# A cross attention on halves of the array, and an expert stage with operands split in high and low parts

**Profiler page.** One profiled execution on the slowest core, in us unless ns is written; L12 is line 12 of the kernel. 1 busy time (PEld: TensorE's weight loads), 2 busy tenths in 40 slices (PEclk: granted clock), 3 DMA queues, 4 the chain that ended last, 5 costly groups with the idle time before them and its releaser, 6 DMA issues. The chain is left out here.

```text
span 3413.7 us, 62807 instructions
## 1 busy us (share of the span) xinstructions
PE 2894.4 (85%) x20071; PEld 2352.8 (69%) x20071; DVE 2002.1 (59%) x4263; ACT 1689.1 (49%) x3898; POOL 1123.7 (33%) x1053
## 2 busy tenths in 40 slices
PE   5999999663299999489999999997768968887998
PEld 3999998552166666377878787886357726766887
DVE  2565564565633333367676676765288648855776
ACT  3666665431022222166666666675467546743332
POOL 2111111102133333245454544431077517730110
PEclk8999999885599999799999999999889989997999
DMA  1111110001266666321111111110000000000001
GB/s 51 31 34 34 31 34 23 14 2 40 73 199 200 198 200 197 139 65 53 58 56 56 57 54 57 54 50 15 19 1 1 1 0 1 1 1 24 23 23 34
DMA packets 114918, 187.88 MB, mean 55 GB/s; under 512 B 21282, under 2 KB 75876, under 8 KB 114164
## 3 DMA queue, kind: packets, MB, share of 16 engines
q1 hardware_dynamic: 95458, 129.27, 12.0%
q0 software_dynamic: 15360, 48.25, 5.1%
q10 hardware_dynamic: 3986, 8.83, 0.7%
HBM read 147.53 MB, written 38.70 MB: 55 GB/s over the span
## 5 line engine op out<-in xcount | busy, mean ns | idle before, releaser
L2605 POOL TENSOR_TENSOR mamba_scan_inp<-mamba_dtu,mamba_scan_b_all 128x512 f32<-128x512 f32 x256 | 319.8, 1273 | 104.2 <-ACT mamba_scan_b_all L2622 50.9
L2730 DVE TENSOR_TENSOR_SCAN mamba_scan_h<-mamba_scan_dec,mamba_scan_inp 128x512 f32<-128x512 f32 x256 | 298.2, 1207 | 29.0 <-ACT mamba_scan_dec L2629 26.1
L711 POOL DMA_INDIRECT chosen_rows<-table,top_slots x192 | 181.7, 946 | 284.2 <-DVE chosen_y L821 243.0
L1838 PE MATMUL cross_ps_s<-cross_kv_t,cross_q_keys 128*128 128x290 f32 x1536 | 254.3, 307 | 21.1 <-ACT cross_kv_t L2020 15.5
L1838 PEld LDWEIGHTS cross_ps_s<-cross_kv_t,cross_q_keys 128*128 128x128 f32 x1536 | 222.6, 191 | 53.0 <-issue 22.1
L2044 ACT ACTIVATE cross_probs<-cross_ps_s,cross_row 128x289 f32<-128x289 f32 x256 | 128.4, 502 | 189.8 <-DVE cross_row L2239 189.6
L1872 PE MATMUL cross_ps_z<-cross_probs_t,cross_kv 128*128 128x512 f32 x768 | 220.9, 410 | 1.1
L2629 ACT ACTIVATE mamba_scan_dec<-mamba_dt,mamba_decay 128x496 f32<-128x496 f32 x256 | 173.3, 679 | 82.0 <-DVE mamba_scan_h L2730 81.9
L361 PE MATMUL moe_experts_pair<-moe_experts_x,moe_experts_wgu 128*128 128x512 f32 x816 | 199.5, 394 | 15.5 <-POOL moe_experts_wd L337 15.5
L1317 POOL TENSOR_TENSOR cross_in_q_own<-cross_Q,cross_in_own 128x512 f32<-128x512 f32 x64 | 67.1, 1049 | 433.1 <-DVE cross_in_q L1512 433.1
L821 DVE TENSOR_SCALAR chosen_y<-chosen_ps_y,chosen_rows 128x256 f32<-128x256 f32 x192 | 81.1, 477 | 208.8 <-PE chosen_ps_y L751 208.8
(11 more groups left out here) (331 smaller groups left out, 7035.6 us busy)
## 6 DMA issues: line engine op xcount, KB each, us to landing
chosen_wgu<-in_L_ffn_up SPq DMA_DIRECT2D x64, 384.0 KB, 3.7
y_rows<-chosen_y SPq DMA_DIRECT2D x64, 384.0 KB, 2.4
cross_in_ctx_t<-in_ctx_t SPq DMA_DIRECT2D x64, 257.0 KB, 2.7
cross_raw<-in_ctx SPq DMA_DIRECT2D x64, 256.0 KB, 2.8
cross_kv_tail<-tail_parts SPq DMA_DIRECT2D x64, 99.0 KB
chosen_wd<-in_L_ffn_down SPq DMA_DIRECT2D x64, 96.0 KB
tail_parts<-cross_latent_parts SPq DMA_DIRECT2D x48, 128.0 KB
moe_experts_wgu<-in_L_ffn_up SPq DMA_DIRECT2D x17, 256.0 KB, 2.6
```

Of the source, the lines that this page charges most:

```text
L711: nc.gpsimd.indirect_dma_start(rows[e % 4][:, r, :], None, table[:, :], bass.IndirectOffsetOnAxis(ap=slots[:, e, r:r + 1], axis=0)).then_i ...
L1838: last = nc.tensor.matmul(ps_s[:, g % 2, 0:COLS], q_keys[a][:, c, s4, g * P:(g + 1) * P], kv_t[s2][b][:, c, :], start=(c == 0 and a + b == 0),
L2605: nc.gpsimd.tensor_tensor(inp[c][:, :], dtu[:, c, q * NQ:(q + 1) * NQ], b_all[s][:, :], ALU.mult).then_inc(fed, 1)
L2730: v.tensor_tensor_scan(h[s][c][:, :], dec[c % 2][:, :], inp[c][:, :], 0.0, ALU.mult, ALU.add).then_inc(scanned, 1)
```

**Old kernel.**

| what | before |
| --- | --- |
| median of 3 | 3416.25 us (3412.93 to 3418.78) |
| profiled execution | 3415.43 us, its span 3413.7 us |
| TensorE, VectorE, ScalarE, GpSimd busy | 2894.4, 2002.1, 1689.1, 1123.7 us |
| cross attention, 100 to 590 us | TensorE busy 488.16 of 490 us, granted clock 0.99 |
| VectorE row maximum of 128x257 | 425 ns |
| ScalarE exponential 128x257, and the read of its sum | 464 and 191 ns |
| ScalarE eviction of turned probabilities, 128x512 | 599 ns |
| memset of v_end (4x16384) by GpSimd | 13.7 us, 46.33 to 60.07; first K matmul at 64.45 us |
| chosen experts: ScalarE silu 128x384, copies 128x384 and 128x256 | 490, 482 and 396 ns |
| chosen experts: VectorE product 128x384 | 548 ns |
| VectorE subtraction of 128x514 with fp32r result | 694 ns |
| GpSimd product 128x512 in the scan of a later stage | 1273 ns |
| K matmuls of the cross attention (fp32r, 258 columns), 12 of them | 1.62 us |

**Reference program.**

```python
def _L0_xattn_ref(q, k, v, Wq, b_q, Wk, b_k, Wv, b_v, Wo, b_o):
    Q = (q @ Wq + b_q).reshape(B, Tq, H, DH)
    K = (k @ Wk + b_k).reshape(B, Tk, H, DH)
    V = (v @ Wv + b_v).reshape(B, Tk, H, DH)
    scores = jnp.einsum('bthd,bshd->bhts', Q, K) / jnp.sqrt(jnp.float32(DH))
    P = jax.nn.softmax(scores, axis=-1)
    out = jnp.einsum('bhts,bshd->bthd', P, V).reshape(B, Tq, D)
    return out @ Wo + b_o
...
    g = jax.lax.ragged_dot(sorted_tokens, jnp.swapaxes(w_gate, 1, 2), group_sizes)
    u = jax.lax.ragged_dot(sorted_tokens, jnp.swapaxes(w_up, 1, 2), group_sizes)
    h = jax.nn.silu(g) * u
    out = jax.lax.ragged_dot(h, jnp.swapaxes(w_down, 1, 2), group_sizes)
```

**Patch.** Cross attention: for each pair of score groups two matmuls use 64 rows of the array each; the attended values are made transposed, 64 columns of the array for each half; the probabilities are multiplied by the inverse row sums on GpSimd before they are turned; VectorE then masks and sums over the four heads of a group. The output projection no longer turns its rows, and its weights are loaded earlier; the memset of v_end moves to the stage before. Chosen experts: weights, x and hidden are split into high (ScalarE) and low (VectorE, GpSimd) parts, and each product is three fp32r products; the edge is now made first.

```diff
                     nc.gpsimd.memset(wd[s][0:P - EDGE, 1, :], 0.0).then_inc(zeroed, 1)
+
+                def low(e):
+                    parts = wgu_parts[e % 2]
+                    pool.wait_ge(wgu_high, e * 2 + 1)
+                    nc.gpsimd.tensor_tensor(packed_edge(parts[1]), edge_of(wgu[e % 4]), packed_edge(parts[0]), ALU.subtract).then_inc(wgu_low, 1)
+                    pool.wait_ge(wgu_high, e * 2 + 2)
+                    nc.gpsimd.tensor_tensor(packed_main(parts[1]), main_of(wgu[e % 4]), packed_main(parts[0]), ALU.subtract).then_inc(wgu_low, 1)
+
                 for e in range(4):
                     gather(e)
+                low(0)
                 for e in range(E0):
-                    if e + 4 < E0:
-                        pool.wait_ge(y_scaled, e + 1)
+                    if e + 1 < E0:
+                        low(e + 1)
+                    if e >= 1 and e + 3 < E0:
+                        pool.wait_ge(y_scaled, e)
                         pool.sem_inc(issued, 1)
-                        gather(e + 4)
+                        gather(e + 3)
...
-                def product(to, weights, e, s, done):
-                    for c in range(KT):
-                        last = nc.tensor.matmul(to[:, 0:N], weights(c), x_t[s % 2][:, c, :], start=(c == 0), stop=(c == KT - 1))
+                def product(to, weights, s, done):
+                    for a, b in PRODUCTS:
+                        for c in range(KT):
+                            last = nc.tensor.matmul(to[:, 0:N], weights(a, c), x_t[s % 2][b][:, c, :],
+                                                    start=(c == 0 and a + b == 0), stop=(c == KT - 1 and b == 1))
                     last.then_inc(done, 1)
...
                 def step(e, i, s):
-                    pe.wait_ge(gu_loaded[s], i * 16 + 16)
-                    pe.wait_ge(x_copied, e * KT + KT)
+                    parts = wgu_parts[s % 2]
+                    pe.wait_ge(wgu_low, e * 2 + 1)
+                    pe.wait_ge(x_low, e * KT + KT)
+                    if at_least(e, 1):
+                        pe.wait_ge(edge_hidden, e)
+                    product(ps_e, lambda a, c: parts[a][:, c, 2 * P:2 * FF], s, edge_made)
                     if at_least(e, 1):
                         pe.wait_ge(main_gated, e)
-                    product(ps_g, lambda c: wgu[s][:, c, 0:P], e, s, gate_made)
+                    pe.wait_ge(wgu_low, e * 2 + 2)
+                    product(ps_g, lambda a, c: parts[a][:, c, 0:P], s, gate_made)
                     if at_least(e, 1):
                         down(e - 1, i - (1 if s == 0 else 0), (s - 1) % 4)
-                        pe.wait_ge(main_hidden, e)
-                    product(ps_u, lambda c: wgu[s][:, c, FF:FF + P], e, s, up_made)
                     if not is_last(e):
                         turn_x(e + 1, i + (s + 1) // 4, (s + 1) % 4)
-                    pe.wait_ge(packed, e + 1)
                     if at_least(e, 1):
-                        pe.wait_ge(edge_hidden, e)
-                    product(ps_e, lambda c: w_edge[s % 2][:, c, :, :].rearrange("p a f -> p (a f)"), e, s, edge_made)
+                        pe.wait_ge(main_hidden, e)
+                    product(ps_u, lambda a, c: parts[a][:, c, P:2 * P], s, up_made)
...
-                act.wait_ge(zeroed, 6)
-                pack(0, 0, 0)
+                        act.wait_ge(up_made, e - 1)
+                    nc.scalar.copy(packed_edge(wgu_parts[s % 2][0]), edge_of(wgu[s])).then_inc(wgu_high, 1)
+                    nc.scalar.copy(packed_main(wgu_parts[s % 2][0]), main_of(wgu[s])).then_inc(wgu_high, 1)
+
+                def down_high(e, i, s):
+                    act.wait_ge(d_loaded[s], i * 48 + 48)
+                    if at_least(e, 2):
+                        act.wait_ge(y_made, e - 1)
+                    nc.scalar.copy(wd_parts[s % 2][0][:, :, :], wd[s][:, :, :]).then_inc(wd_high, 1)
+
+                act.wait_ge(zeroed, 8)
+                up_high(0, 0, 0)
                 take_x(0, 0)
 
                 def step(e, i, s):
+                    act.wait_ge(edge_made, e + 1)
+                    if at_least(e, 1):
+                        act.wait_ge(edge_hidden, e)
+                    nc.scalar.activation(gated[P - EDGE:P, 1, :], ps_e[0:EDGE, 0:N], ACT.Silu).then_inc(edge_gated, 1)
+                    if not is_last(e):
+                        up_high(e + 1, i + (s + 1) // 4, (s + 1) % 4)
                     act.wait_ge(gate_made, e + 1)
                     if at_least(e, 1):
                         act.wait_ge(main_hidden, e)
                     nc.scalar.activation(gated[:, 0, :], ps_g[:, 0:N], ACT.Silu).then_inc(main_gated, 1)
-                    if not is_last(e):
-                        pack(e + 1, i + (s + 1) // 4, (s + 1) % 4)
+                    act.wait_ge(edge_hidden, e + 1)
+                    if at_least(e, 2):
+                        act.wait_ge(y_made, e - 1)
+                    nc.scalar.copy(hidden_parts[s % 2][0][P - EDGE:P, 1, :], hidden[P - EDGE:P, 1, :]).then_inc(edge_high, 1)
+                    down_high(e, i, s)
                     if not is_last(e):
                         take_x(e + 1, s + 1)
-                    act.wait_ge(edge_made, e + 1)
-                    if at_least(e, 1):
-                        act.wait_ge(edge_hidden, e)
-                    nc.scalar.activation(gated[P - EDGE:P, 1, :], ps_e[0:EDGE, 0:N], ACT.Silu).then_inc(edge_gated, 1)
+                    act.wait_ge(main_hidden, e + 1)
+                    nc.scalar.copy(hidden_parts[s % 2][0][:, 0, :], hidden[:, 0, :]).then_inc(main_high, 1)
...
+                def take_low(e, s):
+                    for c in range(KT):
+                        dve.wait_ge(x_copied, e * KT + (c + 1))
+                        nc.vector.tensor_tensor(x_t[s % 2][1][:, c, :], ps_x[:, c, 0:N], x_t[s % 2][0][:, c, :], ALU.subtract
+                                                ).then_inc(x_low, 1)
+
...
                 def step(e, i, s):
+                    dve.wait_ge(edge_gated, e + 1)
+                    if at_least(e, 1):
+                        dve.wait_ge(edge_low, e)
+                    nc.vector.tensor_tensor(hidden[P - EDGE:P, 1, :], gated[P - EDGE:P, 1, :], ps_e[P - EDGE:P, 0:N],
+                                            ALU.mult).then_inc(edge_hidden, 1)
+                    dve.wait_ge(edge_high, e + 1)
+                    nc.vector.tensor_tensor(hidden_parts[s % 2][1][P - EDGE:P, 1, :], hidden[P - EDGE:P, 1, :],
+                                            hidden_parts[s % 2][0][P - EDGE:P, 1, :], ALU.subtract).then_inc(edge_low, 1)
+                    dve.wait_ge(wd_high, e + 1)
+                    nc.vector.tensor_tensor(wd_parts[s % 2][1][:, :, :], wd[s][:, :, :], wd_parts[s % 2][0][:, :, :], ALU.subtract
+                                            ).then_inc(wd_low, 1)
                     if at_least(e, 1):
                         scale(e - 1, i - (1 if s == 0 else 0), (s - 1) % 4)
+                    if not is_last(e):
+                        take_low(e + 1, s + 1)
                     dve.wait_ge(main_gated, e + 1)
                     dve.wait_ge(up_made, e + 1)
-                    nc.vector.tensor_tensor(hidden[s % 2][:, 0, :], gated[:, 0, :], ps_u[:, 0:N], ALU.mult).then_inc(main_hidden, 1)
-                    dve.wait_ge(edge_gated, e + 1)
-                    nc.vector.tensor_tensor(hidden[s % 2][P - EDGE:P, 1, :], gated[P - EDGE:P, 1, :], ps_e[P - EDGE:P, 0:N],
-                                            ALU.mult).then_inc(edge_hidden, 1)
+                    if at_least(e, 1):
+                        dve.wait_ge(main_low, e)
+                    nc.vector.tensor_tensor(hidden[:, 0, :], gated[:, 0, :], ps_u[:, 0:N], ALU.mult).then_inc(main_hidden, 1)
+                    dve.wait_ge(main_high, e + 1)
+                    nc.vector.tensor_tensor(hidden_parts[s % 2][1][:, 0, :], hidden[:, 0, :], hidden_parts[s % 2][0][:, 0, :],
+                                            ALU.subtract).then_inc(main_low, 1)
...
+            if to_zero is not None:
+                @block.gpsimd
+                def _(pool):
+                    nc.gpsimd.memset(to_zero, 0.0).then_inc(zero_set, 1)
...
+            @block.scalar
+            def _(act):
+                for q in range(TILES // CHUNK):
+                    cut = slice(q * CHUNK * P, (q + 1) * CHUNK * P)
+                    for c in range(KT):
+                        nc.scalar.activation(rows_t[:, c, cut], rows_t[:, c, cut], ACT.Identity, bias=b_in[:, c:c + 1]).then_inc(shifted, 1)
+
...
                             q_own[s][:, :, :].rearrange("p c (h q) -> p c h q", q=SEQ),
-                            Q[:, :, bass.ds(t * SEQ, SEQ)].rearrange("p c (o q) -> p c o q", o=1).to_broadcast([P, KT, HPC, SEQ]),
-                            own[:, :].rearrange("p (c h o) -> p c h o", c=1, o=1).to_broadcast([P, KT, HPC, SEQ]),
```

(152 more changed lines are left out.)

132 lines of the change are left out of this document (74 added, 58 removed).

**Effect.** The kernel now needs 2.8% more time.

The changed kernel takes 3509.41 us (median of 4 runs, 3502.90 to 3513.81) where the kernel before takes 3414.84 us: a ratio of 1.0277, with a 95% interval of 1.0259 to 1.0295. It is slower by some 95 us.

A forecast was written before the change was run, and what follows sets the result against it. TensorE bounds both stages before; afterwards a ScalarE and VectorE loop bounds the experts. 3416 - 16 (batches) - 13 (stage start, output projection) - 19 (experts) = 3368 us; with some GpSimd cost 3372 us, range 3325 to 3412.

The forecast's parts named there:

- The expert stage: Chosen experts, changed to three one-pass products: 7.0 to 7.2 us an expert for 7.45, 64 x 0.3 = 19 us gained.
- a loop through ScalarE and VectorE: Chosen experts: chain from the high part of hidden to the product, 7.0 to 7.2 us an expert.
- GpSimd's new work: GpSimd, at 1.27 us for a 128x512 product, may cost some gain back: 3372 us said instead of 3368.
- The seven ScalarE instructions: Chosen experts: from the high part of hidden to that of the down weights, 3.5 us of the loop.
- TensorE's own work: Chosen experts: TensorE's need falls from 7.45 to 5.75 us an expert.
- Six matmuls: Chosen experts: three one-pass products replace a two-pass one, 1.05 us for 1.45.
- the 18 for y: Chosen experts: 18 matmuls for y take 2.3 us against 2.83.
- A batch of the cross attention: Cross attention: a batch ends at 7.8 us where it took 8.06, 64 x 0.25 = 16 us gained.
- GpSimd's multiplication: Cross attention: GpSimd multiplies half the row of probabilities, 128x514, in about 1.05 us.
- The start of the stage: Cross attention: its start, which waited for the 13.7 us memset, gains 8 us.
- the output projection: Output projection of the cross attention: gains about 5 us.
- The way to slower that was named: GpSimd normalising and VectorE ordering: a batch 8.3 us, an expert 7.8 us, 3441 us; chance of slower 0.09.

**Why the prediction was wrong.**

The prediction was 3372 us, with 3412 us as its upper end; the kernel took 3509.41 us, 95 us more than before. The main cause is that VectorE and GpSimd hold each other up when both work on operands in SBUF, and that the changed expert stage lays such instructions side by side on its longest chain. A VectorE subtraction of 64x384 takes 0.556 us alone and, beside GpSimd's two subtractions of the weights, up to 2.31 us, with a median of 2.29 us over the 64 experts. With GpSimd's subtractions cut to a few columns and the number and order of the others as it was, the subtraction took 0.556 us (592 ns at most), an expert 7.37 us instead of 9.0, and the kernel 3404.19 us: 105 us, the whole of the loss and 10 us beyond it. With the full work kept and ScalarE's copies moved so that GpSimd works beside VectorE instructions that read PSUM, the kernel took 3384.64 us.

- The expert stage was to gain 19 us, with a loop through ScalarE and VectorE of 7.0 to 7.2 us for the 7.45 us of before. This is the step that failed. The loop is real, and TensorE does wait for it, but each VectorE instruction in it was priced by what it takes alone, and GpSimd's new work got only 4 us of the whole sum, by its own length. Where the two engines meet, an expert takes 9.0 us, and the stage 106.7 us more than before. The sum was also too small without the meeting: with GpSimd's subtractions cut, the same order took 7.37 us an expert, where the kernel before took 7.40 us and not 7.45, and the stage took 490.3 us for 490.0 before. So the order as changed had about nothing to gain instead of 19 us. The seven ScalarE instructions, put at 3.5 us, take 3.9 us there (from 1153.16 to 1157.08 us), with a wait of 0.41 us for TensorE's edge product among them. With ScalarE's two copies moved, an expert took 7.07 us and the stage 475.1 us, 15 us less than before.
- TensorE's own work was to shrink from 7.45 to 5.75 us an expert. Six matmuls were put at 1.05 us and take 1.20 to 1.31; the 18 for y were put at 2.3 us and take 2.32. With the granted clock at 1.00 TensorE needs 6.2 us an expert (369.58 of 420 us busy at 7.07 us an expert, in the kernel with ScalarE's copies moved). TensorE was 97% busy before and 76% after: that it stops being the limit was right, its need was put 0.5 us too low, and neither decides anything once another engine sets the pace.
- The low granted clock (0.91 for 0.99 in the expert stage) looks like a second cause and isn't one. With six matmuls of no use added per expert it was 1.00 again, the product for the edge took 1.3 us in every expert but the first, instead of up to 2.29, and the kernel took 3503.15 us, with a stage only 2.6 us shorter. What the clock lost was given back by a shorter hold: where the product was slow, VectorE came to GpSimd's work later and waited less.
- A batch of the cross attention was to take 7.8 us for 8.06; it took 8.03, so the 16 us of that term stayed away. GpSimd's multiplication was put at 1.05 us and took 1.045, the transposes were to start 4.0 us after the scores and started after 4.06, and from the values to the next scores it was 2.15 us for the 2.0 put. The 4.0 us came out right by luck: the low part of the context took 1.33 us instead of 0.69 beside GpSimd's multiplication, so K and V of the next batch came late. With that one instruction moved ahead of GpSimd's start, the transposes started 3.60 us after the scores, a batch took 7.69 us and the kernel 23 us less.
- The start of the stage was to gain 8 us and gained 8.5 (the first K matmul at 55.93 instead of 64.45 us); the output projection was to gain 5 us, and from the last matmul of the attention to the next norm's first transposes it is 34.4 before and 28.9 us after, 5.5 us. With the expert stage of the kernel before put back, the kernel took 3394.54 us: 19.5 us less than the kernel before, and by the interval of the ratio 11 to 20 us. The traces put 13.0 us of gain ahead of the norm behind the cross attention in the changed kernel and 16.0 us in this one; the rest lies in later stages whose code is the same.
- The way to slower that was named, GpSimd at 1.3 us a half and the order on VectorE, came to 3441 us. It had the right engines and the wrong mechanism: GpSimd's multiplication took 1.045 us a half and not 1.3, and it was VectorE's instructions that waited.

The Trainium skill has the rule in "SBUF — State Buffer", section "Who interferes with whom": "A DVE instruction with two SBUF inputs contends with a GpSimd instruction that reads SBUF", and in the section "Summary: rules for kernel authors" the second one to issue is blocked until the first finishes. This case agrees in what contends: 2.31 instead of 0.556 us with two inputs in SBUF, and, in the kernel with ScalarE's copies moved, an unchanged 0.55 us for the 126 subtractions of 128x384 with one input in PSUM that ran beside GpSimd. It differs in how long the hold lasts, and there the measurement decides: VectorE's subtraction of the edge was held beyond the end of GpSimd's first instruction, to the end of the second, while one in the cross attention came in as soon as the first had ended. Applied beforehand, it would have asked of each VectorE instruction what GpSimd does at that moment.

**What to carry to other kernels.**

When work is given to GpSimd, don't ask only how long it takes, but which VectorE instructions run beside it: those with both inputs in SBUF waited here for it to end (and it for them), those that read one from PSUM didn't. If such a meeting lies on the chain that sets the length of an iteration, move one of the two by reordering, so that GpSimd works beside PSUM reads; here one moved pair of copies was worth 125 us of 3509, some 20 us of it by the shorter chain alone. A low granted clock behind an idle time can be no more than a sign of the idle time, as here: look for its cause before paying for the clock.

**What the runs showed of the hardware.**

- VectorE's subtraction was not let in between two GpSimd instructions that followed each other. GpSimd's first ran from 1154.26 to 1155.00 us, its second from 1154.95 to 1156.24, and VectorE's, which had started at 1154.36, ended at 1156.67: 0.43 us after the second. (These times are of the kernel with added matmuls; the changed kernel shows the same.)
- That is not so of every pair. In the cross attention of the changed kernel VectorE's subtraction of 128x256 came in between two GpSimd instructions, in nearly every batch: it ended 0.28 us after the first and 0.47 us ahead of the end of the second. It took 0.89 us for 0.42 alone, and the second one, of 128x256, took 0.80 us for 0.61. Why a waiting instruction gets in at one pair and not at the other stays open.

```profile
285.56 1.04 POOL L1390 TENSOR_TENSOR cross_in_probs<-cross_in_probs,cross_in_row 128x514 f32<-128x514 f32 x1 [2.21 <-DVE cross_in_row L1605]
...
285.99 0.89 DVE L1589 TENSOR_TENSOR cross_in_q<-cross_in_q_own,cross_in_q 128x256 fp32r<-128x256 f32 x1
286.56 0.80 POOL L1377 TENSOR_TENSOR cross_in_q_own<-cross_Q,cross_in_own 128x256 f32<-128x256 f32 x1
```

- It works both ways, and the shortest instruction can wait. With 16 elements a row left, GpSimd's first subtraction took 0.23 us and its second, of the same size, which started beside VectorE's, 558 ns on average; it ended 0.08 us after VectorE's.
- GpSimd's issue of an indirect DMA takes 0.94 to 0.96 us, and about 1.26 us for the one that starts beside VectorE's subtraction of 128x384 in SBUF. In the changed kernel 59 of the 60 slow ones start beside that subtraction; with the expert stage of the kernel before, which has no such subtraction, 191 of 192 take 0.94 to 0.96 us. That the subtraction is the cause was not tested by an edit.
- Two matmuls on 64 rows of the array each overlap: six with 258 columns took 0.63 us, against 0.98 us on all 128 rows.
